# Two adjacency compares move from GpSimd to VectorE, and two weight transfers of 127 rows are cut in two

## What was changed

The compares of quarters 0 and 1 of block 0 leave GpSimd's program. VectorE now waits for each quarter's transfer and compares it itself, in the same place as it does for all other quarters: just before the transpose of unit 0 (at the end of chunk 5) and just before that of unit 2 (in the split stage). The two weight transfers of 127 rows are each issued as one of 112 rows and one of 15 rows, on the same queue, and the wait for the weights counts 7 transfers and not 5. The last hunk is in a branch that these inputs do not take.

```diff
--- before.py
+++ after.py
@@ -247,15 +247,17 @@
                                  x_nodes[a, :, bass.ts(c, CP), :]).then_inc(x_loaded[c], 16)
 
             load_x(0)
-
             sp.wait_ge(consts_set, 4)
-            sp.dma_start(wg[1:P, 0, 0:D - 1], w_gcn[0:P - 1, :]).then_inc(weights_loaded, 16)
+            sp.dma_start(wg[1:113, 0, 0:D - 1], w_gcn[0:112, :]).then_inc(weights_loaded, 16)
+            sp.dma_start(wg[113:P, 0, 0:D - 1], w_gcn[112:P - 1, :]).then_inc(weights_loaded, 16)
             sp.dma_start(wg[:, 1, 0:D - 1], w_gcn[P - 1:D - 1, :]).then_inc(weights_loaded, 16)
             sp.dma_start(wa[:, 0, 0:D], w_att[1:P + 1, :]).then_inc(weights_loaded, 16)
-            sp.dma_start(wa[0:P - 1, 1, 0:D], w_att[P + 1:D, :]).then_inc(weights_loaded, 16)
+            sp.dma_start(wa[0:112, 1, 0:D], w_att[P + 1:P + 113, :]).then_inc(weights_loaded, 16)
+            sp.dma_start(wa[112:P - 1, 1, 0:D], w_att[P + 113:D, :]).then_inc(weights_loaded, 16)
             sp.dma_start(a2b[:, :], a_att[D:2 * D, :].rearrange("d o -> o d").to_broadcast([P, D])).then_inc(weights_loaded, 16)
             for c in range(1, CHUNKS):
                 load_x(c)
+
             def load_rows(j, b):
                 sp.dma_start(xt[b][:, :, :], x_rows[j, :, :, :]).then_inc(xt_loaded[b], 16)
 
@@ -305,10 +307,6 @@
             pool.wait_ge(x_loaded[CHUNKS // 2], 16 * QUAD)
             for q in range(NRAW):
                 load_adj(0, q)
-            for q in range(NRAW):
-
-                pool.wait_ge(adj_loaded[q], 16 * QUAD)
-                pool.tensor_scalar(raw[q], raw[q], 0.0, None, ALU.is_gt).then_inc(is_set, 1)
             pool.wait_ge(flag_ready, 1)
             is_wide = pool.value_load(wide_flag[0:1, 0:1])
             with pool.If(is_wide == 0):
@@ -614,7 +612,7 @@
             dve.tensor_copy(wa[:, 1, D:D + 1], ident[:, P - 1:P]).then_inc(consts_set, 1)
 
             def fold_weights():
-                dve.wait_ge(weights_loaded, 16 * 5)
+                dve.wait_ge(weights_loaded, 16 * 7)
                 for h in range(DH):
                     step(dve.scalar_tensor_tensor(out=junk_v[:, h, :], in0=wa[:, h, 0:D], scalar=1.0, in1=a2b[:, :],
                                                   op0=ALU.mult, op1=ALU.mult, accum_out=sc[:, 8 + h:9 + h]))
@@ -714,9 +712,8 @@
                 n = ib * UNITS + u
                 q = u // 2
                 if u % 2 == 0:
-                    if not (isinstance(ib, int) and ib == 0 and q < NRAW):
-                        dve.wait_ge(adj_loaded[q], (ib + 1) * (16 * QUAD))
-                        dve.tensor_scalar(raw[q], raw[q], 0.0, None, ALU.is_gt).then_inc(is_set, 1)
+                    dve.wait_ge(adj_loaded[q], (ib + 1) * (16 * QUAD))
+                    dve.tensor_scalar(raw[q], raw[q], 0.0, None, ALU.is_gt).then_inc(is_set, 1)
                     dve.wait_ge(is_set, ib * QTR + (q + 1))
                 if not (isinstance(ib, int) and ib == 0 and u < 2):
                     dve.wait_ge(scaled, (n - 1) * UT)
@@ -1091,7 +1088,8 @@
                 sigmoid(j, 1)
                 finish(j, j // 2, 1)
             with dve.Else():
-                dve.wait_ge(is_set, NRAW)
+                for q in range(NRAW):
+                    dve.wait_ge(adj_loaded[q], 16 * QUAD)
                 dve.wait_ge(transposed, 2)
                 dve.memset(hmean[:, :], 0.0).then_inc(v_wide_set, 1)
                 for t in range(TILES):
```

## The computation

```python
h = jnp.maximum(_layernorm(x, axis=-1), 0.0)       # x: 8192 x 256 float32
logx = logmap0(h, c)
Wx = logx[:, 1:] @ W_gcn                           # 255 x 255
tmp = jnp.concatenate([zeros, Wx], axis=1)
h_in = logmap0(proj(expmap0(tmp, c), c), c)
h = h_in @ W_att                                   # 256 x 256
e = h @ a_att[:F_] + (h @ a_att[F_:]).T
att = jnp.where(adj > 0, e, MASK_FILL)             # adj: 8192 x 8192 int32
att = jax.nn.softmax(att, axis=1)
emb = proj(jax.nn.elu(att @ h), c)
out = x + expmap0(jax.nn.sigmoid(logmap0(emb, c)), c)
```

## Baseline

| | us |
|---|---|
| median time, not profiled | 1130.28 |
| span of the profiled execution | 1130.5 |
| TensorE matmuls busy | 1030.0 (91%) |
| VectorE busy | 856.8 (76%) |
| ScalarE busy | 858.3 (76%) |
| GpSimd busy | 236.7 (21%) |

### One profiled run, no edit

How to read it: one execution, slowest core, us unless ns; L and a number is a source line. 1 busy time by engine, 2 the same in 40 slices (tenths; PEclk the granted TensorE clock), 3 DMA queues, 4 the chain that set the end, 5 groups by cost and what they waited for, 6 DMA issues and landing times.

```text
span 1130.5 us, 16702 instructions
## 1 busy us (share of the span) xinstructions
PE 1030.0 (91%) x4912; PEld 525.6 (46%) x5003; DVE 856.8 (76%) x1922; ACT 858.3 (76%) x1610; POOL 236.7 (21%) x265
## 2 busy tenths in 40 slices
PE   1933969999999999999999999999999999999991
PEld 1733834444444444444444444445454444444541
DVE  3999889866586858586867676777868686868576
ACT  2942968767878787878787878787878878787873
POOL 0177004222121211212121212030302121210000
PEclk9975989999999999999999999999999999999996
DMA  7950009999799998979696969798999999999011
GB/s 162 219 89 1 1 14 203 219 206 179 123 163 164 156 179 137 197 118 216 103 217 102 216 105 212 121 197 137 181 150 168 150 167 151 166 154 163 1 38 40
DMA packets 157403, 160.58 MB, mean 142 GB/s; under 512 B 5170, under 2 KB 153264, under 8 KB 157360
## 3 DMA queue, kind: packets, MB, share of 16 engines
q0 software_dynamic: 135168, 134.23, 72.8%
q1 hardware_dynamic: 22192, 25.82, 8.9%
HBM read 285.86 MB, written 8.39 MB: 260 GB/s over the span
## 4 chain that ended last, share of the span: by engine, by line
PE 83%; DVE 10%; ACT 2%; issue 2%; SPq 1%; DMA 1%; DVEq 0%; ACTq 0%
PE acc L533 75%; PE hp L557 5%; PE acc L503 2%; DVE junk_v L691 2%; DVE c L644 2%; DVE gbuf L838 2%; DMA xz<-in_x 1%; ACT gbuf L342 1%; DVE gbuf L831 1%; DVE st L639 1%; ACT junk_a L349 1%; DVE mT L724 1%; SPq L256 0%; SPq L253 0%; DVE xz L685 0%
## 5 line engine op out<-in xcount | busy, mean ns | idle before, releaser
L533 PE MATMUL acc<-ms,gbuf 128*128 128x512 bf16 x4005 | 885.9, 380 | 11.4 <-ACT ms L397 4.6
L397 ACT ACTIVATE ms<-mT,s 128x512 bf16<-128x512 bf16 x1024 | 639.3, 708 | 110.0 <-PE acc L533 94.3
L533 PEld LDWEIGHTS acc<-ms,gbuf 128*128 128x128 f16 x4096 | 400.6, 98 | 487.2 <-issue 5.3
L303 POOL DMA_DIRECT2D xz<-in_adj x128 | 86.0, 678 | 514.6 <-DVE mT L724 443.2
L724 DVE STREAM_TRANSPOSE mT<-raw 128x2048 uint32<-128x2048 uint32 x64 | 146.4, 2303 | 55.8 <-ACT ms L397 52.2
L303 POOL DMA_DIRECT2D raw<-in_adj x128 | 108.1, 853 | 261.7 <-DVE mT L724 219.8
L724 DVE STREAM_TRANSPOSE mT<-xz 128x2048 uint32<-128x2048 uint32 x64 | 147.9, 2311 | 13.0 <-ACT ms L397 6.3
L503 PE MATMUL acc<-wg,gbuf 128*128 128x256 f32 x256 | 68.9, 417 | 36.0 <-ACT gbuf L355 17.8
L410 ACT ACTIVATE xz<-xz 128x256 f32<-128x256 f32 x64 | 24.5, 408 | 74.1 <-DVE xz L880 72.3
L719 DVE TENSOR_SCALAR xz<-xz 128x8192 bf16<-128x8192 bf16 x32 | 72.8, 2275 | 0.0
L503 PEld LDWEIGHTS acc<-wg,gbuf 128*128 128x128 f32 x256 | 50.1, 206 | 47.4 <-ACT gbuf L355 23.0
(11 more groups left out here) (131 smaller groups left out, 624.4 us busy)
## 6 DMA issues: line engine op xcount, KB each, us to landing
raw<-in_adj POOLq DMA_DIRECT2D x128, 512.0 KB, 11.1
xz<-in_adj POOLq DMA_DIRECT2D x128, 512.0 KB, 8.9
xz<-in_x SPq DMA_DIRECT2D x32, 256.0 KB, 11.9
xz<-in_x SPq DMA_DIRECT2D x16, 512.0 KB, 8.4
out_rows<-xz SPq DMA_DIRECT2D x16, 512.0 KB, 9.4
wa<-in_L_gnn_W_att SPq DMA_DIRECT2D x1, 128.0 KB
gbuf<-in_L_gnn_a_att SPq DMA_DIRECT2D x1, 128.0 KB
wg<-in_L_gnn_W_gcn SPq DMA_DIRECT2D x1, 127.5 KB
```

What stands on the lines that cost most here:

```text
L303: pool.dma_start(dst, adj_v[ib, a, :, :, q * QN:(q + 1) * QN]).then_inc(adj_loaded[q], 16)
L397: act.activation(ms[:, (u % 2) * UT + j, :], src, ACT.Copy, scale=beta[:, u * UT + j:u * UT + j + 1]).then_inc(scaled, 1)
L533: i = pe.matmul(acc[b][h][:, :], g[:, t, part, h * P:(h + 1) * P], ms[:, t % SLOTS, :], start=(t == 0 and part == 0), stop=(t == TILES - 1 ...
```

## Timing with the edit

The edit saved 3.7% of the run time.

| | before | after |
|---|---|---|
| median, us | 1130.49 (4 runs, 1130.14 to 1131.21) | 1087.75 (4 runs, 1087.65 to 1088.97) |
| ratio | | 0.9627, 95% interval 0.9614 to 0.9641 |
| span of the profiled execution, us | 1130.5 | 1086.0 |
| PE / DVE / ACT / POOL busy, us | 1030.0 / 856.8 / 858.3 / 236.7 | 1027.3 / 822.3 / 857.9 / 195.1 |

The account below looks back on a forecast made before the run. The node stage's chain of waits was taken to run through VectorE, held by GpSimd's compares; from about 200 us TensorE bounds the kernel and only shifts. Sum: 1130.3 - 34 - 6.5 = 1089.5 us, range 1084 to 1098 us.

Parts of the forecast that it names:

- The holds: Node stage: two VectorE instructions, 19.38 and 19.08 us, lie on the chain of waits; their excess, 37.9 us, goes.
- TensorE's clock: Node stage: TensorE, idle meanwhile, restarts at a low granted clock, 0.57 from 85 to 113 us, worth about 1 us more.
- That VectorE is held by the compare as such: Node stage: the long VectorE instructions were read as held by GpSimd while it executes its two compares, 41.76 us in all.
- The two compares on VectorE: End of chunk 5 and split stage: two added compares at 2.28 us each, both charged, 4.6 us.
- The transfers: Start, ahead of the node stage: 8.1 us of issue vanish, two issues of 0.4 us come in; counted as -6.5 us.
- something for bandwidth: Start: last weight transfer and chunk 1 come some 7 us earlier; only 6.5 counted, as bandwidth may come to limit them.
- The way to a slower end: Node stage: long VectorE instructions have another cause and stay, only the added compares count, 1135 us; chance of slower 0.02.

## Afterwards

### Why the prediction was right, and where a size was off

The forecast was 1089.5 us, 1084 to 1098; measured were 1087.75 us, after 1130.49. The main cause is that GpSimd's two compares of 128x8192 elements, 20.9 us each, held VectorE in the middle of the node stage, though no wait in the program tied the two engines together there. With the compares moved alone the kernel took 1099.11 us; with one of the two put back on GpSimd in the changed kernel 1104.55 us, 16.8 us more. The second cause is that the two weight transfers of 127 rows held up the queue ahead of x; with those cut alone it took 1118.76 us. The two parts, 31.4 and 11.8 us, add up to the whole.

**The holds, forecast at 37.9 us and about 1 us for TensorE's clock: right.** From the first copy of z to the end of chunk 5 the kernel after takes 39.0 us less than the kernel before. No run separates the 1 us of the clock; it is what is left over the 37.9 us. TensorE's granted clock from 56 to 85 us went from 0.77 to 1.00, full speed; it was busy there for 27.18 us in place of 11.40. In the kernel with only the transfers cut, where GpSimd's compares began 12 us earlier, the two holds (19.09 and 18.70 us) moved with them and fell on other instructions, so they do not belong to the instruction that shows them.

Which VectorE instructions are held differs by kind. Two-input operations on 8 and on 255 columns were (19.08 and 19.38 us). With the compares in 8 pieces a transpose, which has one input, was not held (2.31 us, as elsewhere), though it began 0.15 us after a piece; a one-input operation on 8 columns was (0.94 us against 0.16). What makes these two differ no trace shows.

**That VectorE is held by the compare as such: right for this kernel, too coarse as a rule.** With each compare cut in pieces but left on GpSimd, the kernel took 1118.11 us with 4 pieces and 1097.17 us with 8, about as fast as with the compares moved (1099.11 us), although GpSimd was busy just as long. The three sizes fit one rule, worked out from the rows of the kernel before (8192 columns) and of the runs with 4 pieces (2048) and 8 pieces (1024): a two-input operation is released 1.9 us before the GpSimd instruction ends. The release is the end of its record less the time that it takes elsewhere (0.41 us on 255 columns, 0.16 us on 8). The rule was found with 1 and 8 pieces, and forecast 1115 us for 4.

| GpSimd instruction, columns | its time, us | a two-input operation that meets its start is held for, us | released before its end, us |
|---|---|---|---|
| 8192 | 20.90 | 18.9 to 19.0 | 84.82 - 82.96 = 1.86 |
| 2048 | 5.37 | 3.3 to 3.4 | 70.50 - 68.64 = 1.86 |
| 1024 | 2.77 | 0.7 to 0.8 | 67.31 - 65.44 = 1.87 |

Small one-input operations are less simple. With 4 pieces the record of one of 8 columns (from 86.83 to 92.09 us) started 0.13 us after a piece and ended 0.03 us after the piece's end, 5.26 us later; but VectorE's next instruction started 3.58 us after the piece, so VectorE lost about as much as with a two-input operation. With 8 pieces the same operation, begun 0.33 and 0.12 us after a piece, took 0.72 and 0.94 us in place of 0.16 and ended 1.71 us before the piece did. One begun in the last 1.9 us of a compare, when two-input operations run freely (0.41 us on 255 columns at 104.07 us in the kernel before), was recorded to about the compare's end: with one compare back on GpSimd from 72.36 to 73.57 us, the compare ending at 73.54, and in the kernel before from 105.02 to 105.71 us, the compare ending at 105.68. There VectorE's next instruction began at 105.10 us and took 0.68 us, as elsewhere, so nothing was delayed. Why the end of the record and the release can fall apart no run shows.

**The two compares on VectorE, forecast at 4.6 us: right.** They cost 2.24 and 2.25 us between marks of the program, in the node stage and in the split stage; 2.29 and 2.28 us each by their own records. Both quarters of the adjacency had arrived.

**The transfers, forecast at 6.5 us: the cause right, the size too small.** I read two long issues (3.77 and 5.16 us) behind the two transfers of 127 rows, took 8.1 us of issue less two more issues, and set off something for bandwidth. That 8.1 us of issue vanish rested on how the rows of a transfer go over the engines, which no run shows; what the runs show is that the issue of the last weight transfer ends at 12.90 us before and at 5.96 us after, 6.94 us earlier. Measured were 10.05 us at the first copy of z. The step that failed is that only the issue was counted. I read the queue's long issues as the sign of a backlog, behind which the last weight transfer stood once it was issued: it took from 12.90 us, the end of its issue, to 21.94 us until VectorE could use it before, and after from 5.96 us to at most 12.14 us. All 9.80 us of VectorE's wait for it vanished. By the DMA view it landed 4.4 us after its issue in the kernel after, at about 10 us, before VectorE was ready for it. The bandwidth set off never came to limit it. A better term would have been the backlog itself: 126.5 + 127 KB at the 24 GB/s at which the transfers crawled from 9.0 to 13.5 us are 253.5 / 24 = 10.6 us, less the 1.1 us that the same bytes take at 225 GB/s, so 9.5 us. This is an estimate made after the measurement.

The cause of the crawl, as far as the runs show it, is the row count of 127. Transfers of 128 rows and as many bytes stand in the same queue in both kernels, and with the two of 127 cut there is no crawl: from 9.0 to 13.5 us the engines moved 24 GB/s in the kernel before and 28 with the compares moved alone, but 223 in the kernel after, 226 with the transfers cut alone and 230 with 64 and 63 rows. Cut into 64 and 63 rows in place of 112 and 15 the kernel took 1087.02 us, so it takes no multiple of 16. That 127 rows go on one DMA engine is an estimate: the mean busy share of 0.07 over 16 engines is that of 0.07 x 16 = 1.1 engines, and no view shows the engines one by one.

**The sum.** -10.05 - 39.0 + 2.24 + 2.25 = -44.6 us, against -44.5 us of the spans and -42.7 us of the medians. From the compare of quarter 2 in block 0 to the end these two profiles run the same distance apart, 44.57 and 44.5 us. But the profiled execution before was 1.6 us slower than the median one, so in the medians about 1.8 us of the gain are missing, and where is not shown. The forecast took off 40.8 us (its last line has 1130.3 - 34 - 6.5 = 1089.5, which is 1089.8; with the -34.4 that -34 was rounded from it is 1089.4). Its one wrong term was 3.5 us too small; that the time came out only 1.8 us below the forecast is in part luck, as the missing 1.8 us made up for half of it.

**The way to a slower end** was that the long VectorE instructions had another cause and stayed, at 1135 us. The run with one compare back on GpSimd shows one hold per GpSimd compare, and rules it out.

What stays open: with the compares moved alone the median is 3 us over the sum of the rows, though the start of the main stage (the compare of quarter 2 of block 0) comes 34.8 us earlier than before, as the sum has it. Up to 3 us of a gain in the first stages can be missing at the end, and no run shows where they go.

### What to carry to other kernels

An instruction of 8 columns that is recorded at 19 us, and elsewhere at 0.16, is not slow, it is held: look for what another engine began just before it and ended soon after it, even where no semaphore joins the two. Work given to GpSimd as "free" has to be costed by what it holds on VectorE; if it has to stay there, cut it into short instructions, since here 8 pieces cost 1097.17 us where one piece cost 1130.5. When an issue takes microseconds, look at the row counts of the transfers before it and try others: here two transfers of 127 rows had issues of 3.77 and 5.16 us behind them, and cut into 112 + 15 or 64 + 63 rows the weight transfers took at most 0.61 us each to issue. And count the whole backlog in front of the transfer that is awaited, not just the issue.

### What the runs showed of the hardware that I had not expected

- Cut from one into 8 instructions, GpSimd's compare takes about the same time (22.09 against 20.9 us) but holds VectorE for about a quarter as long (10.4 against 38.4 us of excess in its records, for both compares).
- A two-input operation gets away 1.9 us before GpSimd's instruction ends at all three sizes. A one-input operation of 8 columns was recorded to the end with 4 pieces (5.26 us) and not with 8 (0.72 and 0.94 us), and with 4 pieces VectorE's next instruction started 3.58 us after GpSimd's piece, where a two-input operation is let go at 3.51 us.
- Two transfers of 127 rows, 126.5 and 127 KB, left the DMA engines at 24 GB/s in all for 4.5 us, where they otherwise moved 210 to 240 GB/s, and what stood behind them came 10 us later.
